# Casting five of eight experts' weights beside the experts' blocks, with a second gather from f32

### Which function is being tuned?

```python
xn = _layernorm(x)
# attention: h = silu(xn W1' + b1) W2' + b2; q,k,v = h Wg' + bg; mask j >= i + 64; out Wo' + bo
# experts, K = 2 of E = 8, H = 4096, D = 1024:
logits = _ln(xf, router_ln_scale, router_ln_bias) @ router_w.T + router_b
topw, topi = top_k(softmax(logits), K); topw = topw / sum(topw)
def expert(ls, lb, W1, B1, W2, B2):
    h = gelu(_ln(xf, ls, lb) @ W1.T + B1, approximate=False)
    return h @ W2.T + B2
out = einsum('te,etd->td', gates, ys)
x = x + attention(xn) + out
```

### What does the change do?

Only the first three experts (192 casts) are cast during MLP and attention, at most 8 casts behind each load of projection weights. The other 320 casts are issued in the experts' stage, 16 in each of 20 blocks (the first three of every five): 4 behind quarter 1, 4 behind quarter 2 and 8 behind quarter 3 of the next block's gathers. `READY[b]` is the last expert that block b may take from the bf16 copy, by position alone: experts up to 2 for blocks 0 to 7, up to 3 for 8 to 13, 4 for 14 to 19, 5 for 20 to 27, 6 for 28 to 33, and 7 from 34 on. For each quarter of each block there are now two gathers into the same tile, the second issued once the first has landed: one from the f32 weights, whose rows are out of bounds unless the block's expert is later than READY, and one from the bf16 copy. The 64 scatters go in groups of 8, one behind each load of projection weights from pair 2 on, where before all fell within pair 2.

```diff
@@ -40,7 +40,16 @@
 
 CROWS = 8
 NCONV = 8
-CASTS = NE * 512 // CROWS
+PER_EXPERT = 512 // CROWS
+CASTS = NE * PER_EXPERT
+EARLY, LATE = 3, 16
+BESIDE = [b for b in range(NBLK) if b % 5 < 3][:(NE - EARLY) * PER_EXPERT // LATE]
+CAST_UPTO = [EARLY * PER_EXPERT + LATE * sum(a <= b for a in BESIDE) for b in range(NBLK)]
+READY = [(EARLY * PER_EXPERT if b < 3 else CAST_UPTO[b - 3]) // PER_EXPERT - 1 for b in range(NBLK)]
 
 
 
@@ -130,7 +139,8 @@
 C_P = C_BLK + NBLK * NE
 C_TOK = C_P + 1
 C_Q = C_TOK + TT
-C_END = C_Q + 4
+C_READY = C_Q + 4
+C_END = C_READY + NBLK
 
 
 def _const_f32():
@@ -138,6 +148,7 @@
     p = np.arange(128)
     c[:, C_PRI:C_PRI + NE] = NE - np.arange(NE)
     c[:, C_E:C_E + NE] = np.arange(NE)
+    c[:, C_READY:C_READY + NBLK] = READY
     c[:, C_THR:C_THR + 8] = [256 * NPAIRB + 128 * o for o in range(NSING)] + [FAR]
     c[:, C_CNT:C_CNT + NCNT] = 128 * np.arange(NCNT)
 
@@ -227,6 +238,7 @@
     bgr = sb("bgr", [128, 24], F32)
     bgv = sb("bgv", [128, 8], BF16)
     widx = sb("widx", [128, NBLK, 4], I32)
+    lidx = sb("lidx", [128, NBLK, 4], I32)
     eidx = sb("eidx", [128, NBLK], I32)
     bidx = sb("bidx", [128, NBLK], I32)
     lists = sb("lists", [128, NUNIT, 2], F32)
@@ -298,6 +310,8 @@
     eb = sb("eb", [128, NBLK], F32)
     same = sb("same", [128, NBLK], F32)
     widf = sb("widf", [128, NBLK, 4], F32)
+    wlat = sb("wlat", [128, NBLK, 4], F32)
+    late = sb("late", [128, NBLK], F32)
     slotf = sb("slotf", [128, 2, TT], F32)
     assert top[0] <= region2 + 16384
 
@@ -387,6 +401,7 @@
     def gpsimd_program(g):
         n_pool = 0
         last_token, last_row = g.to_reg(T - 1), g.to_reg(NE * 512 - 1)
+        last_cast = {e: g.to_reg((e + 1) * 512 - 1) for e in sorted(set(READY))}
 
         def step(ins):
             nonlocal n_pool
@@ -444,40 +459,47 @@
             for si in range(3):
                 g.wait_ge(s_grp, NGRP * (pr - 1) + 8 * (si + 1))
                 projection_weights(pr, si)
-                for i in range((3 if si or pr % 2 else 2) * 64 // CROWS):
+                for _ in range(min(64 // CROWS, EARLY * PER_EXPERT - n_conv)):
                     convert(n_conv)
                     n_conv += 1
-                    if i % (64 // CROWS) == 64 // CROWS - 1 and pr == 2 and n_scat < 2 * TT:
-                        if n_scat == 0:
-                            g.wait_ge(s_fillst, 16)
-                            g.wait_ge(s_pay, 1)
-                        for _ in range(8):
-                            j, t = divmod(n_scat, TT)
-                            n_scat += 1
-                            g.indirect_dma_start(
-                                out=slot_h[:],
-                                out_offset=bass.IndirectOffsetOnAxis(ap=sloti[:, j, t:t + 1], axis=0),
-                                in_=pay[:, j, t, :], in_offset=None).then_inc(s_scat, 16)
+                if pr >= 2 and n_scat < 2 * TT:
+                    if n_scat == 0:
+                        g.wait_ge(s_fillst, 16)
+                        g.wait_ge(s_pay, 1)
+                    for _ in range(8):
+                        j, t = divmod(n_scat, TT)
+                        n_scat += 1
+                        g.indirect_dma_start(
+                            out=slot_h[:],
+                            out_offset=bass.IndirectOffsetOnAxis(ap=sloti[:, j, t:t + 1], axis=0),
+                            in_=pay[:, j, t, :], in_offset=None).then_inc(s_scat, 16)
 
         g.wait_ge(s_S, PER * (NPAIR - 1))
         g.dma_start(wot_sb[:], wot_h.rearrange("(c p) d -> p c d", p=128)).then_inc(s_wot, 16)
         g.wait_ge(s_av, PER * (NPAIR - 1))
         g.dma_start(bo_sb, bo_h[:]).then_inc(s_bo, 16)
 
-        for i in range(NCONV):
-            g.wait_ge(s_conv[i], 16 * len(range(i, CASTS, NCONV)))
         g.wait_ge(s_lists, 16)
         g.wait_ge(s_widx, 1)
 
         def weights(b, q):
+            if q == 0 and (b == 0 or READY[b] > READY[b - 1]):
+                for i in range(NCONV):
+                    g.wait_ge(s_conv[i], 16 * len(range(i, (READY[b] + 1) * PER_EXPERT, NCONV)))
             if b:
                 g.wait_ge(s_m2, 4 * (b - 1) + q + 1)
-                g.wait_ge(s_w[q], 16 * b)
+                g.wait_ge(s_w[q], 32 * b)
             g.indirect_dma_start(
-                out=wq[q][:], out_offset=None, in_=wbf_h[:],
+                out=wq[q][:], out_offset=None, in_=wexp_h[:],
+                in_offset=bass.IndirectOffsetOnAxis(ap=lidx[:, b, q:q + 1], axis=0),
+                bounds_check=last_row, oob_is_err=False).then_inc(s_w[q], 16)
+            g.wait_ge(s_w[q], 32 * b + 16)
+            g.indirect_dma_start(
+                out=wq[q][:], out_offset=None, in_=wbf_h[0:(READY[b] + 1) * 512, :],
                 in_offset=bass.IndirectOffsetOnAxis(ap=widx[:, b, q:q + 1], axis=0),
-                bounds_check=last_row, oob_is_err=False).then_inc(s_w[q], 16)
+                bounds_check=last_cast[READY[b]], oob_is_err=False).then_inc(s_w[q], 16)
 
         def rows_in(b):
 
@@ -536,6 +558,10 @@
                 bias_in(b + 1)
                 for q in range(4):
                     weights(b + 1, q)
+                    if b in BESIDE and q:
+                        for _ in range(LATE // 2 if q == 3 else LATE // 4):
+                            convert(n_conv)
+                            n_conv += 1
                     if q == 1 and b + 2 < NBLK:
                         rows_in(b + 2)
             sums_out(b)
@@ -735,7 +761,7 @@
             b, q = divmod(k, 4)
             nu = len(SEQ[b])
             if which == "first":
-                t.wait_ge(s_w[q], 16 * (b + 1))
+                t.wait_ge(s_w[q], 32 * (b + 1))
                 if q == 0:
                     t.wait_ge(s_xe, 2 * (b + 1))
                 for js in range(8):
@@ -1011,7 +1037,15 @@
                                     cf[:, C_Q:C_Q + 4].unsqueeze(1).broadcast_to([128, NBLK, 4]), ALU.mult, ALU.add))
         step(v.scalar_tensor_tensor(widf[:], same[:].unsqueeze(2).broadcast_to([128, NBLK, 4]), float(SKIP),
                                     widf[:], ALU.mult, ALU.add))
-        v.tensor_copy(widx[:], widf[:]).then_inc(s_widx, 1)
+        step(v.tensor_tensor(late[:], eb[:], cf[:, C_READY:C_READY + NBLK], ALU.is_gt))
+        step(v.scalar_tensor_tensor(wlat[:], late[:].unsqueeze(2).broadcast_to([128, NBLK, 4]), float(SKIP),
+                                    widf[:], ALU.mult, ALU.add))
+        step(v.tensor_copy(widx[:], wlat[:]))
+        step(v.tensor_scalar(late[:], late[:], -1.0, 1.0, ALU.mult, ALU.add))
+        step(v.scalar_tensor_tensor(wlat[:], late[:].unsqueeze(2).broadcast_to([128, NBLK, 4]), float(SKIP),
+                                    widf[:], ALU.mult, ALU.add))
+        v.tensor_copy(lidx[:], wlat[:]).then_inc(s_widx, 1)
 
         v.wait_ge(s_nst[0], 16 * NBB // 2)
         v.wait_ge(s_nst[1], 16 * NBB // 2)
```

### Where does the old version spend its time?

One profiled execution on the slowest core, in us unless ns is written; L12 is line 12 of the kernel. 1 busy time (PEld: TensorE's weight loads), 2 busy tenths in 40 slices (PEclk: granted clock), 3 DMA queues, 4 the chain that ended last, 5 costly groups with the idle time before them and its releaser, 6 DMA issues.

```text
span 3965.2 us, 66227 instructions; the slowest of 8 cores (3912.9 to 3965.2 us)
## 1 busy us (share of the span) xinstructions
PE 3739.6 (94%) x25132; PEld 2038.4 (51%) x25132; DVE 1004.9 (25%) x1933; ACT 1692.0 (43%) x2468; POOL 824.0 (21%) x1113
## 2 busy tenths in 40 slices
PE   6999978889999999999999998999999999999998
PEld 3444322333333333233666666666666666666665
DVE  4444332324243343423111111111111111111111
ACT  2334856678877888653222222222222222222221
POOL 1212243212222221001112212222122122221220
PEclk9999988999999999999999999999999999999999
DMA  8638999999999998534316115134251421612510
GB/s 192 138 65 96 112 79 74 98 110 112 112 112 109 113 111 102 181 137 169 116 55 215 65 41 210 59 126 152 84 182 51 171 89 59 222 54 89 183 59 33
DMA packets 130977, 450.01 MB, mean 113 GB/s; under 512 B 71422, under 2 KB 74478, under 8 KB 118384
## 3 DMA queue, kind: packets, MB, share of 16 engines
q0 software_dynamic: 103040, 386.52, 51.8%
q1 hardware_dynamic: 27632, 59.24, 4.6%
HBM read 1059.16 MB, written 196.75 MB: 317 GB/s over the span
## 4 chain that ended last, share of the span: by engine, by line
PE 72%; DMA 19%; ACT 3%; DVE 3%; issue 2%; POOL 1%; DVEq 0%; ACTq 0%; POOLq 0%; SPq 0%
PE bank L746 23%; PE bank L759 23%; DMA wbf_hbm<-wexp 13%; PE bank L689 6%; PE bank L669 5%; PE bank L620 3%; ACT pbuf L789 3%; PE bank L654 3%; PE bank L602 3%; DMA wq<-wbf_hbm,widx 2%; PE bank L589 2%; PE bank L628 2%; DMA y<-acc,lists 2%; DMA wgs<-wgt 1%; DMA w2ta<-w2t_a 1%
## 5 line engine op out<-in xcount | busy, mean ns | idle before, releaser
L789 ACT ACTIVATE pbuf<-bank 128x1024 bf16<-128x1024 f32 (+1 forms) x1088 | 1104.4, 1024 | 442.4 <-PE bank L669 348.8
L807 ACT ACTIVATE hT<-bank,epar 128x256 bf16<-128x256 f32 (+1 forms) x1248 | 495.6, 452 | 1562.5 <-PE bank L746 1479.8
L746 PE MATMUL bank<-xeT,wq 128*128 128x256 bf16 (+1 forms) x9984 | 1032.1, 265 | 54.1 <-DMA wq<-wbf_hbm,widx 50.1
L746 PEld LDWEIGHTS bank<-xeT,wq 128*128 128x128 bf16 x9984 | 911.9, 99 | 186.9 <-issue 60.9
L759 PE MATMUL bank<-wq,hT 128*128 128x512 bf16 x4544 | 1006.4, 379 | 0.4 <-issue 0.4
L759 PEld LDWEIGHTS bank<-wq,hT 128*128 128x128 bf16 x4544 | 440.8, 98 | 502.1 <-issue 1.8
L689 PE MATMUL bank<-pbuf,vaug 128*128 128x512 bf16 (+2 forms) x2416 | 666.8, 366 | 32.4 <-DVE uden L1106 28.4
L669 PE MATMUL bank<-qT,kT 64*128 64x512 bf16 (+4 forms) x2416 | 433.0, 371 | 41.2 <-ACT pbuf L789 24.8
L402 POOL DMA_DIRECT2D wbf_hbm<-wexp x512 | 258.4, 506 | 922.8 <-DMA wbf_hbm<-wexp 892.2
L477 POOL DMA_INDIRECT wq<-wbf_hbm,widx x156 | 158.9, 1019 | 1260.9 <-PE bank L759 1205.4
L1157 DVE SCALAR_TENSOR_TENSOR acc<-bank,lists,acc 128x512 f32<-128x512 f32 x142 | 97.1, 743 | 1084.6 <-PE bank L759 1084.6
(11 more groups left out here) (165 smaller groups left out, 1603.2 us busy)
## 6 DMA issues: line engine op xcount, KB each, us to landing
wbf_hbm<-wexp POOLq DMA_DIRECT2D x512, 256.0 KB
xb<-x SPq DMA_DIRECT2D x8, 2048.0 KB, 20.6
xr<-x SPq DMA_DIRECT2D x32, 512.0 KB, 4.0
y<-yt SPq DMA_DIRECT2D x32, 512.0 KB, 2.9
nrm_hbm<-nrmbf SPq DMA_DIRECT2D x8, 1024.0 KB, 16.4
wgs<-wgt POOLq DMA_DIRECT2D x24, 256.0 KB
wq<-wbf_hbm,widx POOLq DMA_INDIRECT x156
w1ta<-w1t_a POOLq DMA_DIRECT2D x2, 1024.0 KB, 26.8
```

The lines of the kernel that those rows point to most:

```text
L746: ins = t.matmul(bank[:, m % 3, (js % 2) * BLK:(js % 2) * BLK + 128 * nu], wq[q][:, kc * 1024 + js * 128:kc * 1024 + js * 128 + 128], xeT[ ...
L789: sc.activation(pbuf[:, k % RING, :, 0:n], bank[:, 2 * (k % 2):2 * (k % 2) + 2, 0:n], AF.Exp, scale=0.125).then_inc(s_ex, 1)
L807: sc.activation(hT[:, k % 2, js, 0:n_tok], bank[:, (n // 2) % 3, (js % 2) * BLK:(js % 2) * BLK + n_tok], AF.Gelu, bias=epar[:, b % 4, q * ...
```

### How fast was the old version?

| | before |
|---|---|
| time, median of 3 runs (lowest to highest) | 3989.16 us (3953.93 to 4293.41) |
| profiled execution: time / span of the slowest core | 3966.72 us / 3965.2 us |
| mean granted TensorE clock, by core | 0.976 to 0.982 |
| TensorE (PE) busy | 3739.6 us, 94% of the span |
| ScalarE (ACT) busy | 1692.0 us, 43% |
| VectorE (DVE) busy | 1004.9 us, 25% |
| GpSimd (POOL) busy | 824.0 us, 21% |
| DMA | 450.01 MB; 16 engines full (9 tenths or more) from about 400 to 1500 us |
| casts wbf_hbm<-wexp | 512, issued from 131.7 to 1565.7 us |
| experts' stage | from about 1800 us to the end |

### What happened to the run time?

Slower: a run takes 5.4% more time than it did.

The changed kernel takes 4187.16 us (median; 4183.01 to 4474.71), against 4060.03 us for the kernel of before over all its runs (3953.93 to 4293.41). The ratio is 1.0539, 95% interval 1.0428 to 1.0651: slower, where a change within 2% was forecast, and outside the range of 3920 to 4090 us. Some runs here were disturbed (the cores of one half of the chip, or of both, show a lower granted clock and a longer time); the ratios leave these runs out, and a kernel without enough undisturbed runs has none.

A forecast was written before the change was run, and what follows sets the result against it. TensorE was taken to bound attention (when fed) and the experts' stage; 84 us lost to late loads less 55 gained in attention made about 30 us worse, 4010 us, range 3920 to 4090.

The forecast's parts named there:

- Attention gains 55 us: Attention stage: 40 us of missing TensorE work recovered plus 15 us for projection weights, 55 us gained.
- the 73 us missing between 500 and 750 us: Attention: 241.6 - 169.0 = 73 us of full-clock TensorE work missing in this stretch; 40 expected back.
- 15 of waits for projection weights: Attention: 15 us gained because projection weights no longer wait behind casts.
- casts alone do no harm: Attention at 450 us: with DMA engines equally full, TensorE is busy 39.91 of 40 us at clock 1.00.
- Each load starts late by a landing and an issue: Experts' stage, seven expert changes: four loads each start 3 us late behind an empty f32 gather, 84 us.
- The 3.5 us taken as the longest landing: Experts' stage: upper figure for the empty gather's landing, beside 0.99 us of issue; together taken as 3 us.
- The late casts should cost little: Experts' stage: 16 casts in each of 20 blocks take some 40 us of a 56 us block, costing little.
- no cast is near a usual change of expert: Experts' stage: none of the late casts falls during the usual changes of expert.
- The way to the other side: Both stages: empty gather lands within a microsecond and stalls of 500 to 750 us vanish wholly, giving about 3910 us.

### Why was the prediction wrong?

The kernel became 5.4% slower (ratio 1.0539, 1.0428 to 1.0651) where 30 us, under 1%, had been forecast. The main cause is GpSimd's wait for the empty f32 gather before every load of experts' weights. With that gather and its wait left out, and the late casts kept, the kernel took 0.9876 of the time of before (0.9831 to 0.9922) and the experts' stage 2138 us instead of 2318. With the gather still issued, into another tile and with shorter rows, and only the wait gone, the stage took 2169 us in one profiled execution. The forecast had this wait at 84 us. Alone it cost 116, and about 180 with the late casts beside it. That the two parts would act on each other is what the prediction missed.

Point by point:

- *Attention gains 55 us: 40 of the 73 us missing between 500 and 750 us, and 15 of waits for projection weights.* It gained 69 us by the median core, 41 between the two slowest. Busy time times granted clock in those 250 us rose from 169 to 208 us on the slowest core, 39 of the 73, and TensorE's waits for projection weights on core 0 fell from 63 us to none. The cause given was only half right. The prediction blamed the 64 scatters and held that casts alone do no harm. With all casts kept, and the scatters spread over three pairs as in the change, the experts started 1930 us in, against 1775 with the casts moved (medians of cores 0 to 3, scatters spread in both): the casts that are gone make the gain. Spreading the scatters with all casts kept is a loss of some 40 us (1930 against 1888 with them bunched, on the same cores, the double gather in both). Whether it helps once the casts are few was not tested.
- *Each load starts late by a landing and an issue, 3 us, 28 times: 84 us.* The mechanism was right and the term too small. Added alone to the kernel of before, the double gather made the stage 116 us longer and the kernel 2.4% slower (1.0165 to 1.0320). TensorE's waits for weights on core 0 rose by 94 us, from 35.2 to 129.6, which is near 84. Of the other 23 us on that core 21 go with the clock: its first products with experts' weights are busy 1055.4 us instead of 1034.5, at a mean granted clock of 0.964 instead of 0.978. The 3.5 us taken as the longest landing was the median of another transfer, the scatter of the sums.
- *The late casts should cost little.* This is the step that failed, and it carries the miss. Moved alone, with one gather, they made the stage 61 us longer, and on top of the double gather they cost 125 us (241 less 116). The two parts together cost 64 us more than the sum of the two alone (61 and 116).

(The forecast of 4010 us is 29 us over 3981, where the median of before then stood at 3989; the 8 us play no part.)

What stands behind the failed step: the prediction set the casts' 40 us of DMA time against a block's 56 us and found room. The bandwidth was there, but GpSimd's time was not. GpSimd issues all gathers, scatters and casts of this stage in program order, and stops to wait for landings. In one block with casts that was read in full (core 5, from 3197 to 3259 us) it waits for four empty gathers, two of them behind 4 casts each, and then for the scatter of the sums, behind 8 casts: 36 us of waiting in a loop of 61.8 us, against 56 us of TensorE's work, and none of it for TensorE. How the slack went is seen in how long GpSimd waits for TensorE before it can issue the loads of weights, over the whole stage on core 0: 1198 us in the kernel before, 844 with the casts moved alone, 623 with the double gather alone, 241 with both. So it comes late to the change of expert, and there the loads no longer queue back to back. At one change on core 0 of the changed kernel, TensorE waited 12.5 us for the first load and 3.5 to 6.4 for each of the next three. With the f32 gather kept only in the 15 blocks where the expert can change, and the other 24 blocks without it, the stage fell from 2318 to 2246 us, though no weights are moved in those 24: 72 us were the price of the empty gathers there, most of it for being late. The last change of expert, where the block ahead of the one in which the loads are issued has no casts, shows the same from the other side: there the changed kernel waits 16.2 us for weights and the one with the double gather alone 16.1, while at the changes behind casts it is 33 to 38 us against 16 to 21.

The prediction also held that no cast is near a usual change of expert. On core 0 the change comes at the single block, the fifth of each five, and its loads are issued during the fourth. But GpSimd starts on the fourth only when the third block's sums have landed, and their scatter stands behind the 8 casts issued at the end of the third (15.6 us at the change that was read, with the casts moved alone). That is why moved casts cost 61 us even with one gather. On core 0 of that kernel the waits for weights all lie at changes of expert: 12.6 to 18.2 us at each of the five in the middle, where the kernel before waits 3.8 to 5.7, and 4.6 at the last against 4.7 before. No run moved the casts away from the third block alone.

Lost busy time has a second price, the clock. After a wait of a change the first product of 64 matmuls takes 8.8 us where it takes 7.0 later (chain of waits in the changed kernel, core 5: start, duration, what; the first line is the wait for a scatter at that change):

```profile
2400.23 15.69 DMA y<-acc,lists
2426.25 8.81 PE bank L772 x64
2438.52 6.99 PE bank L772 x64
```

Over 2600 to 3000 us the granted clock is 0.92, against 0.98 before, mean values between the two levels of 1.2 and 2.4 GHz. On core 0 the waits for weights rose by 183 us and the stage by 235. Of the 52 us between them 46 are matmuls at the lower clock: the first products of all blocks are busy for 1080.4 us on that core, where they took 1034.5 before.

The way to the other side that was named (an empty gather that lands within a microsecond, and no stalls left between 500 and 750 us) did not come. Some 34 of the 73 us stayed on the slowest core, and the quickest landings took 2.1 us, the median 3.9, the longest 14.9 (core 0, f32 gathers):

```profile
DMA to landing us min/median/max: 2.1/3.9/14.9
```

The Trainium skill, DMA: Bandwidth & Descriptors, section on the anatomy of one DMA on the gpsimd path, gives about 2.0 us of fixed cost for each DMA. This trace agrees for an empty queue: on core 5, with nothing ahead, the second gather is issued 2.86 us after the first, 0.99 of it the issue and 1.87 the wait:

```profile
3988.81 0.99 POOL L494 DMA_INDIRECT wq<-wexp,lidx  x1 [6.28 <-PE bank L785]
3991.67 0.99 POOL L499 DMA_INDIRECT wq<-wbf_hbm,widx  x1 [1.87 <-DMA wq<-wexp,lidx]
```

The same page of the Trainium skill says, in the section that two DMAs through the same engine are not ordered, that within one queue of one engine descriptors start in order, and that the completion semaphore is the ordering a kernel has. The traces agree with the first: with the double gather alone and no cast in the queue, GpSimd waited 9.4, 11.4 and 13.9 us for the empty gathers of one change, each behind a load. By the second, the wait between two gathers into one tile cannot just be dropped; no run here shows what would happen.

### What carries over to other kernels?

A wait on a DMA in the program of the engine that issues the others costs what stands ahead of it in the queue, not the DMA's own time (here 1.9 us with nothing ahead, 5.8 and 7.8 behind 4 casts, 9 to 14 behind a load of weights): price it with the queue as it stands then, and add up the issuing engine's whole loop against the block. Work that fits the bandwidth may still break the issue order; count it in landings waited for, not in bytes. A fallback that usually moves nothing should be issued where nothing waits for it, or only where it can be needed: leaving it out of 24 of 39 blocks gave back 72 us.

### What was not expected of the hardware?

An indirect gather whose rows are all out of bounds still costs about 1 us of issue and 144 packets (the software queue carries 103040 packets before and 125504 after, with 156 gathers more, and 22464 / 156 = 144). Its landing of 2.1 us rules out that its 8.39 MB are moved, yet the profile's HBM read counts them: 2367.80 MB instead of 1059.16, and (2367.80 - 1059.16) / 156 = 8.39. With the f32 gather in 15 blocks only, 60 such gathers, it shows 1562.49, again 8.39 each, and with skipped rows of 16 columns 1060.46, 8 KB each. So this counter goes by the rows asked for. The queue's bytes, 386.52 MB before and 386.61 after, do not count them, and are the ones to believe here.
